# Moving the low part of the key features from VectorE to GpSimd in a macaron layer (mixture of experts, linear attention, mixture of experts)

### What does this kernel compute?

```python
x = x + 0.5 * ffn(layernorm(x))
x = x + attention(layernorm(x))
x = x + 0.5 * ffn(layernorm(x))

# attention, for each head (cosformer)
Qp, Kp = relu(x @ Wq + bq), relu(x @ Wk + bk)
V = x @ Wv + bv
Qc, Qs = Qp * cos(t), Qp * sin(t)        # t = pi / (2 T) * position
Kc, Ks = Kp * cos(t), Kp * sin(t)
# running sums over the tokens: S = sum of k v^T, z = sum of k, for cos and for sin
out_t = (qc @ S_cos + qs @ S_sin) / max(qc . z_cos + qs . z_sin, 1e-6)
return out @ Wo + bo
```

### What does the change do?

`k_low` moves from the end of VectorE's step to the end of GpSimd's step: behind the trig products of the next queries and whatever gathers, scatters, bias or power operations that step carries, and ahead of the low part of the queries of the next step. It waits for the high part of the key features, and for the state products of the step before, which read `k_lo`. VectorE's `k_features`, which overwrites `k_trig`, now waits for `k_lo_done` of the step before.

```diff
@@ k_features, on VectorE
                 to = k_trig.rearrange("p (c g f) -> p c g f", g=2, f=DH)
+                at_least(v, a["k_lo_done"], s)
                 wait_apart(v, a["pk_done"], s + 1)
...
-            def k_low(s):
-                v.wait_ge(a["k_hi_done"], s + 1)
-                nc.vector.tensor_tensor(k_lo, k_trig, k_hi, ALU.subtract).then_inc(a["k_lo_done"], 1)
@@ end of VectorE's step_body
                                         ALU.mult).then_inc(a["o32_done"], 1)
-                ahead(n, u, hp, lambda u_, to: k_low(s + 1))
...
             k_features(0, 0, 0)
-            k_low(0)
@@ attention_pool, on GpSimd
+            def k_low(s):
+
+                g.wait_ge(a["k_hi_done"], s + 1)
+                at_least(g, a["st_done"], s)
+                nc.gpsimd.tensor_tensor(k_lo, k_trig, k_hi, ALU.subtract).then_inc(a["k_lo_done"], 1)
+
             g.wait_ge(in_tab, 16 * TABLES)
             trig_q(0, 0)
+            k_low(0)
...
                         if at >= 0:
                             scatter(g, 2, (at + 1,) if at else (0, 1))
+                        if s < NHP * NBLK - 1:
+                            k_low(s + 1)
             add_bias(NBLK - 1)
```

### Where does the old version spend its time?

One profiled execution on the slowest core, in us unless ns is written; L12 is line 12 of the kernel. 1 busy time (PEld: TensorE's weight loads), 2 busy tenths in 40 slices (PEclk: granted clock), 3 DMA queues, 4 the chain that ended last, 5 costly groups with the idle time before them and its releaser, 6 DMA issues.

```text
span 1371.0 us, 32918 instructions
## 1 busy us (share of the span) xinstructions
PE 961.6 (70%) x12872; PEld 761.7 (56%) x12872; DVE 1010.0 (74%) x2109; ACT 709.2 (52%) x1014; POOL 749.3 (55%) x635
## 2 busy tenths in 40 slices
PE   4203397777898787887897888878989594558810
PEld 3202396666676565665575666656667483547710
DVE  7883474569788989889889888898888673327834
ACT  2100275545676575575665675747757372335600
POOL 2277602241686766676575555558878506443354
PEclk9998699789999999999999999999989797679965
DMA  9312133221000000000000000000000122223222
GB/s 330 139 68 71 44 99 83 71 76 52 6 10 8 8 8 5 7 8 8 7 8 2 1 2 2 2 5 17 13 14 13 36 71 72 65 66 86 83 83 56
DMA packets 69508, 61.77 MB, mean 45 GB/s; under 512 B 8304, under 2 KB 60016, under 8 KB 69104
## 3 DMA queue, kind: packets, MB, share of 16 engines
q1 hardware_dynamic: 60448, 42.64, 10.2%
q0 software_dynamic: 8192, 16.79, 3.9%
q10 hardware_dynamic: 720, 0.23, 0.1%
HBM read 30.80 MB, written 28.84 MB: 43 GB/s over the span
## 4 chain that ended last, share of the span: by engine, by line
PE 26%; DVE 22%; POOL 20%; issue 18%; ACT 8%; another core or an unknown queue 4%; DMA 1%; DVEq 0%; POOLq 0%; ACTq 0%; SPq 0%
POOL xs L636 5%; POOL arena_a L1376 5%; POOL arena_a L1358 3%; DVE arena_a L1232 3%; PE bank L1043 3%; DVE arena_c L828 3%; ACT arena_c L1153 3%; PE bank L967 2%; PE bank L742 2%; POOL arena_b L665 2%; PE bank L744 2%; PE bank L743 2%; DVE xn_new L426 2%; PE bank L969 2%
## 5 line engine op out<-in xcount | busy, mean ns | idle before, releaser
L803 ACT ACTIVATE arena_c<-bank,s_pre 128x1024 f32<-128x1024 f32 x92 | 102.4, 1113 | 266.9 <-PE bank L744 137.8
L636 POOL DMA_INDIRECT xs<-xhl,slot_idx x128 | 146.6, 1145 | 97.5 <-issue 56.7
L1376 POOL TENSOR_TENSOR arena_a<-arena_a 128x1024 f16<-128x1024 f32 x64 | 139.8, 2184 | 51.6 <-ACT arena_a L1153 50.5
L665 POOL DMA_INDIRECT arena_b<-ys,slot_idx x96 | 98.7, 1028 | 126.6 <-DMA ys<-arena_b 98.9
L1358 POOL TENSOR_TENSOR arena_a<-arena_b,trig_rows 128x512 f32<-128x512 f32 x128 | 160.1, 1271 | 6.8 <-issue 6.8
L757 PE MATMUL bank<-wdn_hi,arena_c 128*128 x736 | 136.4, 225 | 28.7 <-issue 16.7
L1153 ACT ACTIVATE arena_c<-arena_a 128x1024 f16<-128x1024 f32 x64 | 67.6, 1057 | 159.6 <-DVE arena_a L1232 159.6
L759 PE MATMUL bank<-wdn_lo,arena_c 128*128 x736 | 136.3, 225 | 18.2 <-issue 18.2
L758 PE MATMUL bank<-wdn_hi,arena_c 128*128 x736 | 136.3, 225 | 16.8 <-issue 16.8
L828 DVE SCALAR_TENSOR_TENSOR arena_c<-arena_c,s_h 128x1024 f16<-128x1024 f32 x92 | 125.5, 1364 | 20.0 <-ACT arena_c L808 15.7
L835 DVE COPY arena_b<-bank 128x256 f32<-128x256 f32 x92 | 39.1, 425 | 111.6 <-remote 73.7
(11 more groups left out here) (227 smaller groups left out, 3805.6 us busy)
## 6 DMA issues: line engine op xcount, KB each, us to landing
arena_b<-xs SPq DMA_DIRECT2D x92, 128.0 KB
ys<-arena_b SPq DMA_DIRECT2D x92, 128.0 KB
xs<-arena_c SPq DMA_DIRECT2D x2, 3072.0 KB, 18.1
arena_a<-in_w_up SPq DMA_DIRECT2D x1, 2048.0 KB, 12.8
arena_b<-in_w_down SPq DMA_DIRECT2D x1, 2048.0 KB, 13.3
xs<-xhl,slot_idx POOLq DMA_INDIRECT x128
out_x<-x_tok SPq DMA_DIRECT2D x8, 256.0 KB
arena_b<-ys,slot_idx POOLq DMA_INDIRECT x96
```

The costliest lines, as they stand in the source:

```text
L636: nc.gpsimd.indirect_dma_start(d["xs"][half], bass.IndirectOffsetOnAxis(slot_idx[:, half, choice, t:t + 1], axis=0), xhl[:, half, t, :], N ...
L665: nc.gpsimd.indirect_dma_start(rows_of(q)[:, t, choice, :], None, d["ys"][half], bass.IndirectOffsetOnAxis(slot_idx[:, half, choice, at:at ...
L1376: nc.gpsimd.tensor_tensor(q_lo, arena_a[:, 0:2 * BLK], q_hi, ALU.subtract).then_inc(a["q_lo_done"], 1)
```

### How long did it take before?

| what | value |
|---|---|
| median of three executions | 1359.47 us (1358.45 to 1366.1) |
| the profiled execution: its time, its span | 1372.97 us, 1371.0 us |
| busy over the whole span: PE, VectorE, ScalarE, GpSimd | 70%, 74%, 52%, 55% |
| 760 to 860 us, inside the attention: PE, VectorE, ScalarE, GpSimd | 85.48, 86.20, 67.87, 56.20 us of 100 |
| `k_low` on VectorE (L1237) | 64 times, first at 347.7 us, last at 1063.6 us, median 1216 ns |
| 420 to 1080 us: L1257 (`probs`) waited for PE L1043 (the scores) | 35.0 us in 50 waits |
| 420 to 1080 us: GpSimd L1379 (`s_lo`) waited for ScalarE L1202 (`s_hi`) | 110.9 us in 52 waits |

### What happened to the run time?

The edit cost 8.3% of the run time.

The changed kernel takes 1474.28 us (median of ten, 1469.52 to 1480.19) against 1360.33 us for the kernel before, measured along with it: a ratio of 1.0827, 95% interval 1.0796 to 1.0857, or 114 us slower. The prediction had the direction, but it expected 51 us, and the time lies above its range, which ended at 1440 us.

The account below looks back on a forecast made before the run. At the change ScalarE and TensorE, not VectorE, were taken to set the time. Losses of 30, 12, 12 and 14 us (68), less 15 saved, were given as about 51 us: 1410 us, range 1378 to 1440.

Parts of the forecast that it names:

- the relief on VectorE: Taking `k_low` (1.22 us) off VectorE: saves only where `probs` did not wait, some 14 of 64 steps, about 15 us.
- The new ring: Scores' end over states, `s_hi`, trig products and GpSimd's key low part: 9.9 us a step, 11.2 with one indirect transfer.
- The short step: A short attention step before the change, from `k_hi` at 699.92 to `k_features` at 708.94: 9.0 us.
- steps with much `beside` work are already longer and lose little: Attention steps with much `beside` work: already longer than short steps of 9.0 us, so little loss; no size of their own.
- 12 short steps: Some 12 short steps besides block 0 and the 15 with two scatters: lose 1 us each, 12 in all.
- five starts of blocks: Among 7 block starts, where the bias stands ahead of `k_low`: lose 2 us each, 14 for all 7.
- The scatter steps: The 15 attention steps with two scatters: lose about 2 us each, 30 in all.
- The ring with two indirect transfers: The path from the scores' end to GpSimd's key low part, with two indirect transfers: 12.5 us a step.
- The way to the other side: State products hide behind `probs`, GpSimd's idle 2.37 us before `s_lo` absorbs the operation: 1345 us; faster by over 0.5%: 0.08.

### Why the prediction had the direction right and the size wrong

The main cause of the 114 us: GpSimd makes the low part of the keys after everything else in its step and takes 2.15 us for it (1.27 on VectorE), so TensorE's state products, which had been ready with the scores, wait for it. VectorE's idle time ahead of the running states, which those products release, went from 13.6 to 106.8 us. With TensorE's wait taken away (the low part is then left out of the result, GpSimd's work is the same) the kernel took 1425 us, 49 less; with the same operation put ahead of the bias, gathers, scatters and power operations of its step 1418 us, 56 less.

The 66 and 58 us by which these two are still slower than the kernel before are in part a second price of the same move: GpSimd's operations and VectorE's subtraction of the score parts keep each other out. Without the wait that subtraction took 2260 ns a time instead of 1385 in the kernel before, 56 us over 64 steps; with the operation put ahead 1717 ns, 21 us. In the changed kernel it takes 1225 ns, so this price is not in its 114 us: the wait pushes that subtraction behind the queries' low part.

Point by point:

- **That the relief on VectorE is worth little was right, and its size was still too large.** The prediction gave it up to 15 us. With the low part left out on every engine, the kernel took 1353 us, ratio 0.9964 (0.9930 to 0.9998): 5 us of the 81 that VectorE no longer works, since the scores release the masking and its idle time rose from 39.6 to 105.5 us. The 15 came from 64 steps less 50 waits, but those 50 waits were counted over 56 of the steps; over all 64 the masking waits for the scores 57 times, which leaves 7 steps and at most 9 us. Its losses added up to 68 us, and 68 less 15 is 53, not the 51 that it went on with.
- **The new ring was right.** The prediction had the path from the scores over the states, their high and low parts and the trig products to the key's low part at 11.2 us a step with one gather; in block 0 the steps take 11.2 us, and the block lost 14.3 us where 12 was forecast. The short step of the kernel before, which the prediction read as 9.0 us, is 9.5 us there.
- **The step that failed: "steps with much `beside` work are already longer and lose little".** These are the steps in which VectorE also carries pieces of the layers around the attention. The forecast for blocks 1 to 5 came to some 22 us (12 short steps at 1 us, five starts of blocks at 2 us); they lost 54, and 31 of these in their second and third steps. VectorE's side work doesn't cover GpSimd's late work: in the first step of a block GpSimd waits for VectorE's sum, as it did before (7.3 us idle in block 2), then does the bias and the gather, and only then the low part; in the next step the power operations stand ahead of it. In block 2 the low part ends at 557.80 and 572.56, and VectorE idles 3.37 and 3.83 us ahead of the states; these steps take 14.30 and 15.95 us instead of 11.82 and 11.05. The prediction took the pieces that VectorE has in a step as slack, and beyond the bias at the starts of blocks it didn't count which pieces GpSimd has in that same step.
- **The scatter steps were sized too small.** 2 us each for 15 steps, 30 in all, was forecast, 34 with the starts of these two blocks; they lost 43.8. The ring with two indirect transfers was forecast at 12.5 us; in block 7, from the low part of the states at 1130.83 to the next at 1144.58, it is 13.75. GpSimd idles 3.36 us there until the states arrive, 2.13 in block 0; TensorE's granted clock, as the state products run, is 0.50 there (1125.6 to 1128.8 us) and 1.00 in block 0 (393.8 to 396.0). The 1.2 us between the two idle times are what the ring has over the forecast.
- **A term was left out: TensorE's clock.** At the start of block 2 TensorE first stands idle, as before (5.4 us), and then again for 3.19 us for the low part; the granted clock from 553.0 to 557.8 us is 0.50, which is 1.2 GHz, and it is still 0.50 in the state products behind the wait. In the kernel before, it was back at 1.00 by 538.0 in the step that answers to it. Over blocks 1 to 5 the granted clock fell from 0.97 to 0.91, over the last two from 0.95 to 0.87. With six products put into the wait, in the second and third steps of blocks 1 to 5 and in all steps of the last two, the clock was 0.95 in both stretches and the kernel took 1456 us, 11 to 18 less. The filling covers only some of the waits, so this need not be the whole of the clock's part.
- **The way to the other side** was that GpSimd's idle time ahead of the states' low part takes up the operation and the late products hide behind the masking. GpSimd does still idle 2.13 us there in block 0, but it doesn't help: that idle time is itself part of the ring, spent waiting for states that are late.

What stays open: the 49, the 56 and the 11 to 18 us are not shares that add. An extra subtraction of the same size on GpSimd that nobody waits for, with VectorE's part as before, cost 141 us, while VectorE's two subtractions grew by 77 and 58 us in all; a wait of TensorE for it cost only 27 more, in one execution. No run has GpSimd make the low part with neither the wait nor the collisions, so what its load costs by itself is not shown.

### What carries over to other kernels?

Idle time of an engine in every step doesn't make an operation that is moved there free: ask when its input is there, what stands ahead of it in that engine's list in each kind of step, and who waits for its result; a ring from the result back to the engine's own input sets a new step time. Idle time of the engine that is relieved is the first thing to look at: where it already waits right behind the operation, as VectorE did here for the scores, the relief only makes the wait longer. Before operations are put on GpSimd, look at which operations of VectorE with two SBUF inputs they would meet.

### What did the runs show of the hardware?

VectorE and GpSimd shut each other out, and VectorE can lose several times in a row. With GpSimd making the low part of the keys but TensorE not waiting for it, VectorE in block 1:

```profile
442.64 6.92 DVE L1272 TENSOR_TENSOR arena_b<-arena_b 128x1024 f16<-128x1024 f32 x1 [0.31 <-ACT arena_b L1154]
```

and GpSimd:

```profile
440.61 2.14 POOL L1368 TENSOR_TENSOR extra<-arena_a,arena_c 128x1024 f16<-128x1024 f32 x1
442.69 2.14 POOL L1380 TENSOR_TENSOR arena_a<-arena_a 128x1024 f16<-128x1024 f32 x1
444.78 0.43 POOL L1383 TENSOR_TENSOR arena_c<-arena_c 128x130 f16<-128x130 f32 x1
445.17 0.87 POOL L1384 TENSOR_TENSOR arena_c<-arena_c 128x390 f16<-128x390 f32 x1
446.00 2.47 POOL L1355 TENSOR_TENSOR arena_a<-arena_b,trig_rows 128x512 f32<-128x512 f32 x2
```

A subtraction of 1.23 us takes 6.92: it ends at 449.56, about 1.1 us after GpSimd's row of operations without a gap (448.47). The Trainium skill, "SBUF — State Buffer", section "Who interferes with whom", says that a VectorE instruction with two SBUF inputs contends with a GpSimd instruction that reads SBUF, and that the order of issue decides which of the two blocks. The trace agrees that the two keep each other out; but VectorE's subtraction, which began at 442.64, was passed over by five GpSimd instructions that began later, so here the measurement decides: a row of GpSimd operations without a gap kept VectorE out until its end.
